# A reordered opening of the projection stage, and 96 matrix turns on PE during the first load

## What was changed

DVE adds x1 as soon as layer 0 is done; half of the first split of w comes next, then the low part of tile 0, the other half, and only then the rope tables. On ACT the sines come after the first split and the first high part. In the first eight units the turn of x1 of tiles 1 to 3 comes on PE after six of the unit's twelve products, not behind all of them, and the high and low parts of that tile stand on ACT and DVE ahead of that unit's own work, not behind it. PE turns the identity 96 times into a PSUM bank that nothing reads, as soon as the constants are there.

```diff
--- before.py
+++ after.py
@@ -183,7 +183,7 @@
         reduced = [crossed[:, i, :] for i in range(2)]
         l0_ps = [pa(f"l0_ps{i}") for i in range(2)]
         turn_ps = [pa(f"turn_ps{i}") for i in range(2)]
-        x1t_ps, _ = pa("x1t_ps"), pa("unused_ps")
+        x1t_ps, warm_ps = pa("x1t_ps"), pa("warm_ps")
         proj_ps = [pa(f"proj_ps{i}") for i in range(2)]
         stage_a.close()
 
@@ -665,10 +665,11 @@
                 act.dma_start(qk_w[:, w, :], src.partition_broadcast(P)).then_inc(s_qkw, 16)
             act.dma_start(subject_sb[:, :], subject).then_inc(s_subject, 16)
 
-            act.wait_ge(s_angle, 1)
-            act.activation(straight[:, 0], reduced[0], ACT.Sin).then_inc(s_trig, 1)
-            act.activation(straight[:, 1], reduced[1], ACT.Sin).then_inc(s_trig, 1)
-            act.activation(straight[:, 2], reduced[1], ACT.Sin, scale=-1.0).then_inc(s_trig, 1)
+            def trig():
+                act.wait_ge(s_angle, 1)
+                act.activation(straight[:, 0], reduced[0], ACT.Sin).then_inc(s_trig, 1)
+                act.activation(straight[:, 1], reduced[1], ACT.Sin).then_inc(s_trig, 1)
+                act.activation(straight[:, 2], reduced[1], ACT.Sin, scale=-1.0).then_inc(s_trig, 1)
 
             def split_w(j, c, landed, quarters=range(KC)):
 
@@ -713,9 +714,10 @@
                     u, t = BODY * i + n, tile_of_layer_0(i, n)
                     if first and n == 0:
                         split_w(0, 0, 1)
-                    if t == 0:
+                    if t is not None and first:
                         high_part(t)
                     if first and n == 0:
+                        trig()
                         split_w(1, 1, 1)
                     if first and n == BODY - 1:
                         split_w(2, 0, 2)
@@ -730,7 +732,7 @@
                         scale(u - 2, n - 2)
                     if not (first and n < RING):
                         stage(u - RING, n - RING, BODY // RING * i + (n - RING) // RING)
-                    if t is not None and t > 0:
+                    if t is not None and not first:
                         high_part(t)
 
             for i in range(GROUP_ITERS):
@@ -841,6 +843,9 @@
         @block.tensor
         def _(pe):
             pe.wait_ge(s_const, 16 * N_CONST)
+            for _ in range(96):
+                pe.transpose(warm_ps[:, 0:P], ident, ident)
+
             def turn_x1(t):
                 pe.wait_ge(s_x1, t + 1)
                 if t >= 1:
@@ -863,7 +868,7 @@
                                          start=(k == 0), stop=(k == KC - 1))
                 last.then_inc(s_l0, 1)
 
-            def project(n, t, c, j):
+            def project(n, t, c, j, turning=None):
 
                 xs = slice(t * P, (t + 1) * P)
                 for k in range(KC):
@@ -873,6 +878,8 @@
                         last = pe.matmul(proj_ps[n % 2][:, :], a[:, k, xs], w[:, c, k],
                                          start=(k == 0 and w is w_hi and a is x1t_hi),
                                          stop=(k == KC - 1 and a is x1t_lo))
+                    if k == 1 and turning is not None:
+                        turn_x1(turning)
                 last.then_inc(s_proj, 1)
 
             def turn(u, n):
@@ -898,8 +905,9 @@
                         pe.wait_ge(s_cross, u - 1)
                     t_of_unit, half = place(i, n)
                     new_block = n < 2 if first else n % GT == 0
-                    project(n, t_of_unit, half, 2 * i + half if new_block else None)
-                    if t is not None and t > 0:
+                    project(n, t_of_unit, half, 2 * i + half if new_block else None,
+                            turning=t if first and t != 0 else None)
+                    if t is not None and not first:
                         turn_x1(t)
                     if not (first and n < 3):
                         turn(u - 3, n - 3)
@@ -1109,20 +1117,6 @@
                 dve.drain()
                 last = dve.tensor_scalar(reduced[way], reduced[way], -SIN_LIMIT, None, ALU.max)
             last.then_inc(s_angle, 1)
-            dve.wait_ge(s_trig, 3)
-            dve.wait_ge(s_qkw, 32)
-            H = D // 2
-            for w in range(2):
-                for half in range(2):
-                    here, other = (qk_w[:, w, x * H:(x + 1) * H].unsqueeze(1).to_broadcast([P, NT, H])
-                                   for x in (half, 1 - half))
-                    cosine, sine = (straight[:, x].rearrange("p (t f) -> p t f", f=H)
-                                    for x in (0, 1 if half else 2))
-                    dve.tensor_tensor(table[:, 2 * w, :, half * H:(half + 1) * H], cosine, here, ALU.mult)
-                    last = dve.tensor_tensor(table[:, 2 * w + 1, :, half * H:(half + 1) * H], sine, other,
-                                             ALU.mult)
-            last.then_inc(s_table, 1)
-            dve.wait_ge(s_table, 1)
 
             def split_w(j, c, quarters=range(KC)):
 
@@ -1130,6 +1124,24 @@
                     dve.wait_ge(s_whi, KC * j + k + 1)
                     dve.tensor_tensor(w_lo[:, c, k], w_raw[:, c, k * HID:(k + 1) * HID],
                                       w_hi[:, c, k].bitcast(F32), ALU.subtract).then_inc(s_wlo, 1)
+
+            H = D // 2
+
+            def tables():
+                dve.wait_ge(s_trig, 3)
+                dve.wait_ge(s_qkw, 32)
+                for w in range(2):
+                    for half in range(2):
+                        here, other = (qk_w[:, w, x * H:(x + 1) * H].unsqueeze(1).to_broadcast([P, NT, H])
+                                       for x in (half, 1 - half))
+                        cosine, sine = (straight[:, x].rearrange("p (t f) -> p t f", f=H)
+                                        for x in (0, 1 if half else 2))
+                        dve.tensor_tensor(table[:, 2 * w, :, half * H:(half + 1) * H], cosine, here, ALU.mult)
+                        last = dve.tensor_tensor(table[:, 2 * w + 1, :, half * H:(half + 1) * H], sine, other,
+                                                 ALU.mult)
+                last.then_inc(s_table, 1)
+                dve.wait_ge(s_table, 1)
+
 
             def layer_0_sum(t):
                 c = t % 2
@@ -1153,10 +1165,12 @@
                     if new is not None:
                         layer_0_sum(new)
                     if first and n == 0:
-                        split_w(0, 0)
-                    if new == 0:
+                        split_w(0, 0, (0, 1))
+                    if first and new is not None:
                         low_part(new)
                     if first and n == 0:
+                        split_w(0, 0, (2, 3))
+                        tables()
                         split_w(1, 1)
                     if first and n == BODY - 1:
                         split_w(2, 0)
@@ -1180,7 +1194,7 @@
                     last.then_inc(s_cross, 1)
                     dve.tensor_reduce(sumsq[:, n % 4], square[:, n % 2].rearrange("p (g d) -> p g d", g=G),
                                       AX_X, ALU.add).then_inc(s_sumsq, 1)
-                    if new is not None and new > 0:
+                    if new is not None and not first:
                         low_part(new)
 
             for i in range(GROUP_ITERS):
```

## What the kernel has to compute

```python
x = x + einsum('bsi,boi->bso', x, L0_weight[adapter])            # layer 0: a 512x512 matrix per sequence
x = x + attention(x, Wq, Wk, Wv, Wo, caches, pages, lens)        # 32 query heads, 8 key heads, D = 128
#   inside: q = rope(rmsnorm(x @ Wq.T, q_w), pos);  k = rope(rmsnorm(x @ Wk.T, k_w), pos);  v = x @ Wv.T
#   pos = lens[b] + token;  keys: 512 of a paged cache and the 32 new ones
x = x + einsum('bct,bcd->bdt', x, L2_weights[subject])
x = x + x @ W.T + 2 * top2_mixture_of_lora(x, language)
```

## Where the time went without the edit

| | |
|---|---|
| time, median of 3 runs | 1303.99 us (1303.51 to 1306.3) |
| profiled execution, its time and span | 1307.7 us, 1305.9 us |
| PE / DVE / ACT / POOL busy, share of the span | 91% / 65% / 62% / 50% |
| granted TensorE clock, mean | 0.967 |
| constants landed, first work of DVE | 7.90 us |
| tile 0 landed, first product on PE | 20.59 us |
| first table product and first sum x1 on DVE | 25.38 us, 30.32 us |
| first product of unit 0 on PE | 34.07 us |

### One profiled run, no edit

How to read it: one execution, slowest core, us unless ns; L and a number is a source line. 1 busy time by engine, 2 the same in 40 slices (tenths; PEclk the granted TensorE clock), 3 DMA queues, 4 the chain that set the end, 5 groups by cost and what they waited for, 6 DMA issues and landing times.

```text
span 1305.9 us, 27559 instructions
## 1 busy us (share of the span) xinstructions
PE 1182.9 (91%) x7914; PEld 1016.7 (78%) x7914; DVE 842.8 (65%) x1812; ACT 810.6 (62%) x1822; POOL 649.1 (50%) x630
## 2 busy tenths in 40 slices
PE   2789997799989999999998999989999486999998
PEld 0467786588878999899898998989899475777773
DVE  6467886688705777677676776757777363455552
ACT  1266776688826888788787888868788311222210
POOL 0246779888800556546455555536544243364300
PEclk9899999999989999999999999989999798999999
DMA  8998747755452988888898888887889569558101
GB/s 342 411 377 312 269 150 244 254 153 172 149 143 63 317 285 289 291 265 271 296 304 263 286 275 295 284 289 265 290 271 297 195 220 302 181 167 257 58 1 64
DMA packets 223261, 314.05 MB, mean 240 GB/s; under 512 B 20420, under 2 KB 184772, under 8 KB 214084
## 3 DMA queue, kind: packets, MB, share of 16 engines
q1 hardware_dynamic: 201826, 245.18, 56.4%
q0 software_dynamic: 20480, 67.13, 15.4%
q10 hardware_dynamic: 866, 0.79, 0.2%
HBM read 266.75 MB, written 46.27 MB: 240 GB/s over the span
## 4 chain that ended last, share of the span: by engine, by line
PE 48%; SPq 16%; issue 14%; DVE 9%; DMA 7%; POOL 3%; ACT 3%; DVEq 1%; ACTq 0%; POOLq 0%
PE proj_ps L873 14%; PE acc L1012 8%; SPq L377 8%; PE o_ps L965 8%; PE s_ps L933 6%; SPq L371 4%; PE pt_ps L943 3%; DMA kt<-kcache 3%; PE acc L1050 2%; PE l_ps L861 2%; DVE k_lo L1214 2%; PE turn_ps L883 2%; DVE wo_lo L1280 2%; POOL straight L585 1%; DMA inv_b<-inv_scratch 1%
## 5 line engine op out<-in xcount | busy, mean ns | idle before, releaser
L575 POOL DMA_INDIRECT vt<-vcache,v_now x256 | 280.4, 1095 | 68.1 <-issue 56.5
L965 PE MATMUL o_ps<-probs_t,vt 128*128 128x128 f32 x2048 | 276.2, 278 | 7.9 <-DVE o_sb L1237 4.3
L1246 DVE CUSTOM_DVE_ANT_0 probs<-s_ps,mask 128x544 f32<-128x544 f32 x256 | 184.1, 719 | 128.8 <-issue 128.0
L965 PEld LDWEIGHTS o_ps<-probs_t,vt 128*128 128x128 f32 x2048 | 252.8, 194 | 11.9 <-issue 11.8
L1214 DVE TENSOR_TENSOR k_lo<-kt,k_hi 128x544 fp32r<-128x544 f32 x256 | 184.7, 722 | 31.8 <-ACT k_hi L748 31.8
L748 ACT ACTIVATE k_hi<-kt 128x544 fp32r<-128x544 f32 x256 | 166.6, 651 | 42.5 <-DMA kt<-kcache 42.3
L791 ACT ACTIVATE probs_t<-pt_ps 128x512 f32<-128x512 f32 x256 | 151.0, 590 | 64.5 <-PE pt_ps L943 63.0
L805 ACT ACTIVATE probs<-probs,low 128x544 f32<-128x544 f32 x256 | 189.3, 740 | 0.0
L625 POOL TENSOR_TENSOR new_p<-probs,small 128x128 f32<-128x128 f32 x64 | 37.2, 581 | 283.6 <-ACT probs L805 283.6
L873 PE MATMUL proj_ps<-w_hi,x1t_hi 128*128 128x512 f32 x384 | 162.2, 422 | 14.9 <-DVE x1t_lo L1146 9.8
L933 PE MATMUL s_ps<-k_hi,q_hi 128*128 128x288 f32 (+1 forms) x512 | 171.8, 336 | 1.9 <-DVE low L1246 1.8
(11 more groups left out here) (111 smaller groups left out, 2198.3 us busy)
## 6 DMA issues: line engine op xcount, KB each, us to landing
kt<-kcache SPq DMA_DIRECT2D x512, 128.0 KB
w_sb<-w SPq DMA_DIRECT2D x33, 1024.0 KB, 10.1
w_raw<-wqkv SPq DMA_DIRECT2D x22, 1024.0 KB, 7.3
qk_scratch<-staged SPq DMA_DIRECT2D x80, 256.0 KB, 3.2
q_raw<-qk_scratch SPq DMA_DIRECT2D x32, 512.0 KB, 4.4
inv_b<-inv_scratch SPq DMA_DIRECT2D x8, 2048.0 KB, 15.8
o_scratch<-o_sb SPq DMA_DIRECT2D x31, 512.0 KB
o_raw<-o_scratch SPq DMA_DIRECT2D x7, 2048.0 KB, 11.4
```

Source lines behind the costliest of these rows:

```text
L575: pool.indirect_dma_start(vt[:, k, j], None, vcache.rearrange("r (f n) -> (r f) n", f=HALVES), bass.IndirectOffsetOnAxis(ap=v_now[:, c, f ...
L965: last = pe.matmul(o_ps[:, h, 0:P], vt[:, f, j, h * D:(h + 1) * D], probs_t[:, n % 2, j * P:(j + 1) * P], start=(j == 0), stop=False)
L1246: dve.tensor_tensor_reduce(probs[:, n % (2 * PER)], scores_ps, mask[:, n // HK % 2], -SCALE, 3e38, ALU.add, ALU.min, low[:, n % 4:n % 4 + 1])\
```

## Timing with the edit

Change in run time: -0.42%.

The changed kernel took 1298.43 us (median of six runs, 1294.21 to 1302.22) beside 1303.75 us for the kernel before on the same chip. The ratio is 0.9958, with an interval of 0.9938 to 0.9978. The profiled execution took 1300.29 us. The forecast was 1294.0 us, with a range of 1290.0 to 1299.5.

A forecast was written before the change was run, and what follows sets the result against it. The opening was taken to be bound in turn by the adapter weights' load and a PE, DVE and ACT chain. Gains of 6.5 and 4.5 us, 11 less 1 for waits, gave 1294.0 us, range 1290.0 to 1299.5.

The forecast's parts named there:

- 11 less 1: Whole kernel: 11 us won in the opening of the projection stage, less 1 us for waits on DVE and ACT.
- The first sum would no longer wait behind the tables: Opening: PE's 4.40 us wait for x1 goes; sum at about 26, first projection at about 28 in place of 34.
- up to 6.5 of its 11 us: Opening up to the products of tile 3, at 67.17 before: at most about 6.5 us won, limited by loads.
- 96 turns would end near 21 us: Start of PE: turns begun cold at about 8 raise the clock by tile 0's landing; layer 0 takes 3.6 us.
- Tile 3 would land near 60.5 us: Opening loads: full DMA engines land tile 3 near 60.5 whatever PE does, so PE waits for loads, partly cold.
- Behind tile 3, 4.5 us more: Behind tile 3: the mid-unit turn removes most of a 3.5 us gap and the low clock after it, 4.5 us.
- The gain would stay to the end: After the opening: PE is full, buffers come free as much earlier, so the 11 us less 1 should stay.
- The forecast slower case: Opening: turns stay at the low clock, end at 35, layer 0 starts 14 us late; about 1311 us, slower 0.04.

The follow-up runs named there:

- the second measurement: The whole changed kernel, unaltered, run once more beside the kernel before on the same chip: ratio 0.9968 (0.9946 to 0.9990).

## Afterwards

### Why the time fell in the range, with the credit in the wrong place

**The size of the gain.** A gain of 10 us was forecast (11 less 1) and 5.3 us were measured. The time of 1298.43 us lies in the range by 1.1 us only; by the ratio of the second measurement it would be 1299.6 us, just above the range's end of 1299.5. That it fell inside is partly luck. Unit 8, the landmark below, is the ninth unit of projections and the first behind the reordered stretch.

**The main cause.** The kernel became 5.3 us faster (ratio 0.9958, 0.9938 to 0.9978) because x1 of the tiles 1 to 3 is turned in the middle of a unit, with its high and low parts put ahead of that unit's own work on ACT and DVE, so that the low part is ready when the next unit begins. That edit alone, on the kernel before, brought unit 8 from 86.35 to 77.74 us and the time to 0.9897 of before (0.9869 to 0.9926). All the rest of the change without it brought unit 8 to 85.08 only, and the time to 1.0024 (0.9998 to 1.0050). What the edit removes stands in the timeline of the kernel before, the first products of the units 2, 4 and 6 (start us, us, line, tiles, idle before and what ended it):

```profile
49.24 0.65 PE L873 MATMUL proj_ps<-w_hi,x1t_hi 128*128 128x512 f32 x1 [2.83 <-DVE x1t_lo L1146]
...
63.67 0.50 PE L873 MATMUL proj_ps<-w_hi,x1t_hi 128*128 128x512 f32 x1 [2.39 <-DVE x1t_lo L1146]
...
77.27 0.80 PE L873 MATMUL proj_ps<-w_hi,x1t_hi 128*128 128x512 f32 x1 [2.67 <-DVE x1t_lo L1146]
```

PE stood 2.83, 2.39 and 2.67 us ahead of the units 2, 4 and 6 until DVE had the low part of x1: 7.9 us. Two of the three units also began at the low clock (0.65 and 0.80 us for a product that takes 0.50).

**The first sum would no longer wait behind the tables, and unit 0 would start near 28 us: right, and worth nothing.** Unit 0 started at 27.62 in place of 34.07. But the prediction derived up to 6.5 of its 11 us, those won up to tile 3, from this earlier opening, and counted the mid-unit turn only behind tile 3: that is the step that failed. PE then waited 6.18 us for tile 1, which landed at 38.41 us as the end of about 11.5 MB (the tiles 0 and 1 and two blocks of w; DMA moves 397 to 418 GB/s in each stretch of 10 us from 10 to 60). Behind the wait the clock was low, as it had been from 28.65 us, in the middle of unit 0: tile 1's products took 5.57 us where the kernel before took 3.64, so unit 1 began 1 us later than before, at 43.90 for 42.95. With everything but the mid-unit turn, tile 3's products started at 67.18, where they had been (67.09). The 5.2 us won up to tile 3 in the whole change are won by the mid-unit turn of the tiles 1 and 2, not by the earlier sum: with that turn alone they started at 61.32. The 6.5 us of the forecast came near these 5.2 all the same, because its limit, the landing of tile 3, holds whichever edit reaches it.

**96 turns would end near 21 us and tile 0's products take 3.6 us: right, and worth nothing at unit 8.** They ended at 20.4 and the products took 3.64 us. The working behind the first number does not come out, though: by its own price of 0.15 us a turn at the high clock (0.60 for four) 96 turns from 8 us end past 22; in a row of 96 a turn took 0.13 us (12.51 for all). Left out of the whole change, they moved unit 8 by 0.3 us, and to the earlier side (78.05 for 78.33), since the wait for tile 1 absorbs what they win; the clock fell again at 28.65 us, before that wait, so tile 1 gained nothing from them either (5.57 us with the turns, 4.99 without). Put alone into the kernel before, they moved unit 8 by nothing (86.33) and the time to 1.0027 (1.0003 to 1.0050). The Trainium skill's page "TensorE: Matmul & The Clock Gate", in "What's actually happening", says that the array is throttled by default and that activity releases the throttle; the trace agrees, with 3.64 us after the turns and 6.08 without.

**Tile 3 would land near 60.5 us and hold PE: right, 1.4 us too early.** Its products started at 61.85, with 0.81 us of PE's idle time put down to that load. With about half the bytes in the tiles 1 to 7 (two of their four adapter matrices left out, so that the result is another) tile 1's products started at 32.89, tile 3 held nobody, and unit 8 started at 70.62. So the loads bound the opening once the waits on x1 are gone. The account of the 8.0 us at unit 8 closes with them: 7.9 us of waits and 3.0 us of low clock were to be won (the twelve products of the units 2 and 6 took 4.61 and 4.36 us where 2.97 and 3.01 are the warm times), and of these 10.9 us 0.95 went to the later unit 1, 0.81 to the wait for tile 3 and 1.27 to the wait for its sum, which leaves 7.9, for 8.0 measured.

**Behind tile 3, 4.5 us more: too much, it was 2.8.** (From 5.2 us at tile 3's products to 8.0 at unit 8.) The gap behind unit 5 did go and unit 6 ran at the high clock. But PE had been idle for only 2.67 us of that gap of 3.5; the rest were turns, which stay. With 1.35 us of low clock that is 4.0 us to be won. And tile 3's sum started 2.1 us after its products had ended (65.49 to 67.61), so PE, with half a unit done, waited 1.27 us for it, which leaves 2.8. The other waits of that sum were long over; the one left is that its buffer be free, that is, for the store of tile 1's x1, issued at 52.12 us behind the loads of tile 3 and of two blocks of w:

```profile
52.12 0.60 SPq L414 DMA_DIRECT2D x_scratch<-x  x1
```

That store took 15.4 us to land, until 67.5, and the sum began at 67.61. In the three other runs that turn x1 in mid-unit under the full loads the sum began within 0.1 us of that landing too (51.31 + 15.6 and 67.01; 50.08 + 17.2 and 67.33; 51.19 + 16.4 and 67.67). With the lighter loads the store landed at 56.8, and the sum followed its products without that wait. An earlier store alone was not tried.

**The gain would stay to the end: mostly.** Of 8.0 us at unit 8, 7.4 were left at the end of the profiled execution, 5.3 in the first six runs and 4.2 (0.32%) in the second measurement. The prediction took nothing off for this; its 1 us was for waits on DVE and ACT. A cost of the turns is the difference that the runs show: with them the stretch from the first output product to the last product takes 257.7 to 261.3 us in five traces, without them 255.2 to 256.0 in three, and the whole change without the turns took 0.9893 of before (0.9855 to 0.9931, four runs), where it took 0.9958 with them. What links the turns to that stretch is open, and the size of their cost in the whole change is not settled: the trace of that run is of an execution of 1300.60 us, no shorter than the 1300.29 with them, and with the lighter loads, turns included, the time fell by 17 us where unit 8 stood 15.7 us earlier. Open too is why the times without the turns fell by 13 to 14 us, when their landmarks at unit 8 show 8.3 to 8.6. The stretch from the first to the last score product differs from trace to trace, 606.8 to 617.2 us, without order by the edits, and single times of one kernel scatter by 8 to 16 us.

The forecast slower case, turns that stay at the low clock until 35 us, did not occur.

### What to carry to other kernels

An operand that the next unit needs should be begun in the middle of the current one, where the work that follows covers the hops through the other engines; here this moved the turns of three tiles and cost no instruction. Before an opening is reordered, work out from bytes and the measured GB/s when the second and third load will land: what comes out earlier than that is spent waiting, and may begin at the low clock behind the wait. Test the parts of a combined change alone: here one carried the gain, one did nothing, and one went with a small loss (0.27% when put alone).

### What the runs showed of the hardware that was not expected

- PE's 96 turns in the first 20 us go with a longer output stage, a thousand us later: 257.7 to 261.3 us in five traces, 255.2 to 256.0 in three without them; alone they cost 0.27% (0.03% to 0.50%). The cause was not found.
- DVE's subtraction of two SBUF operands (128x1024) takes 1.22 us alone and 1.95 to 3.40 us in the rows read while POOL multiplies in SBUF. The Trainium skill's page "SBUF — State Buffer", in "SBUF: two separate sides", says that a DVE operation with two SBUF inputs and a GpSimd operation that reads SBUF exclude each other for a whole instruction; the rows agree with it as far as they go, 3.11 us beside a POOL group of four that took 10.84.
- A store of 256 KB, issued while the queue was full of loads, took 12.8 to 15.7 us to land in the changed kernel between 30 and 70 us, and the sum of tile 3 waited for the one of 15.4.
- With the copy ahead of the sines, ACT loads a second function table, 1.28 us at 26.86 us, where the kernel before has one load at 4.35 us only. It delayed the rope tables, but in the changed kernel PE did not wait for them: the load of tile 1 came later.
